# Silu as one ScalarE function in a Mamba mixer, in place of tanh and a VectorE product

**Profile.** The page is one execution under the profiler, slowest core; times in us unless marked ns, Lnnn a source line. Parts: engine busy times, 40 slices in busy tenths (PEclk is TensorE's granted clock), DMA queues, the critical chain, the costliest instruction groups (busy, mean ns, idle before and its releaser), DMA issues.

```text
span 760.7 us, 9795 instructions
## 1 busy us (share of the span) xinstructions
PE 587.6 (77%) x3058; PEld 340.2 (45%) x3058; DVE 610.5 (80%) x976; ACT 473.1 (62%) x725; POOL 582.7 (77%) x494
## 2 busy tenths in 40 slices
PE   2433555769987898779977998689878985998497
PEld 1212213426653464436644565257434653465255
DVE  6878577989888997989898988898898978895152
ACT  3377789787567856776777756886675464341321
POOL 0107899699978998889879996989889978997122
PEclk9665556999999999889997999899999997899699
DMA  8322324234532462336233643233324432431021
GB/s 320 155 83 92 124 93 166 84 92 149 172 128 67 142 221 89 90 130 206 84 105 93 206 144 115 88 124 117 105 90 142 138 105 83 139 122 40 0 84 48
DMA packets 43043, 90.80 MB, mean 119 GB/s; under 512 B 5584, under 2 KB 28496, under 8 KB 41840
## 3 DMA queue, kind: packets, MB, share of 16 engines
q1 hardware_dynamic: 42992, 90.18, 35.5%
HBM read 85.57 MB, written 3.54 MB: 117 GB/s over the span
## 4 chain that ended last, share of the span: by engine, by line
POOL 37%; PE 21%; issue 20%; DVE 10%; ACT 8%; DMA 2%; SPq 1%; POOLq 0%; DVEq 0%; ACTq 0%
POOL hc L1649 19%; POOL work L1668 7%; POOL ya L1657 5%; PE pf L550 5%; PE pf L794 3%; POOL xl L1628 3%; PE pg L550 3%; DVE hs L1304 2%; PE pg L679 2%; PE pf L726 2%; PE pf L711 2%; PE pf L724 2%; DVE stats L1219 1%; ACT xs L900 1%; DVE xc L1246 1%
## 5 line engine op out<-in xcount | busy, mean ns | idle before, releaser
L1304 DVE TENSOR_TENSOR_SCAN hs<-decay,pb 128x512 f32<-128x512 f32 x192 | 234.4, 1221 | 42.3 <-ACT decay L1025 12.9
L1649 POOL TENSOR_TENSOR hc<-hs,cg 128x512 f32<-128x512 f32 x168 | 217.7, 1297 | 29.7 <-DVE hs L1304 29.6
L1657 POOL TENSOR_TENSOR ya<-ya,hc 128x512 f32<-128x512 f32 x144 | 184.1, 1279 | 11.3
L794 PE MATMUL pf<-w,work 128*128 128x192 f32 x576 | 108.1, 331 | 11.4 <-POOL work L1668 11.2
L794 PEld LDWEIGHTS pf<-w,work 128*128 128x128 f32 x576 | 96.5, 191 | 24.9 <-POOL work L1668 16.6
L1668 POOL TENSOR_TENSOR work<-work,cwg 128x512 f32<-128x512 f32 x64 | 81.5, 1274 | 29.9 <-DMA cwg<-cw_home 18.4
L666 PE MATMUL pb<-bc,sel 96*128 96x512 bf16 x128 | 54.4, 427 | 60.0 <-DVE hs L1304 57.6
L1296 DVE TENSOR_TENSOR pb<-pb,ut 128x512 f32<-128x512 f32 x128 | 87.7, 685 | 8.3 <-PE pb L666 8.1
L1025 ACT ACTIVATE decay<-dt,a_neg 128x504 f32<-128x504 f32 x128 | 89.9, 705 | 4.3 <-DVE hs L1304 3.4
L550 PE MATMUL pf<-x_parts,w_hi 128*128 128x512 f16 x240 | 68.7, 397 | 3.9 <-ACT cvt L973 3.9
L1649 POOL TENSOR_TENSOR ya<-hs,cg 128x512 f32<-128x512 f32 x24 | 30.3, 1274 | 50.1 <-DVE hs L1304 37.0
(11 more groups left out here) (216 smaller groups left out, 1159.3 us busy)
## 6 DMA issues: line engine op xcount, KB each, us to landing
cg<-c_home SPq DMA_DIRECT2D x64, 512.0 KB, 3.6
cg<-c_home SPq DMA_DIRECT2D x128, 128.0 KB, 3.8
cwg<-cw_home SPq DMA_DIRECT2D x32, 512.0 KB, 4.1
xs<-in_x_dram SPq DMA_DIRECT2D x7, 1536.0 KB, 7.7
out_dram<-h SPq DMA_DIRECT2D x8, 384.0 KB, 2.6
work<-in_w_dram SPq DMA_DIRECT2D x2, 1152.0 KB, 11.9
xs<-in_x_dram SPq DMA_DIRECT2D x2, 768.0 KB, 6.4
w<-in_w_dram SPq DMA_DIRECT2D x1, 864.0 KB, 14.7
```

The lines of the kernel that those rows point to most:

```text
L794: last = mm(tok_tile(2, tt), eh[k % EH_RING][:, tt * P:(tt + 1) * P], w2[:, e, :], start=False, stop=(k == EX - 1), skip_group_check=True)
L1304: v.tensor_tensor_scan(hs[u % H_RING], decay[u % A_RING], b[:], 0.0, ALU.mult, ALU.add).then_inc(s_h_ready, 1)
L1649: g.tensor_tensor(dst, hs[u % H_RING], cg[slot][:, j, :], ALU.mult).then_inc(s_hc_ready, 1)
L1657: g.tensor_tensor(ya[:, j, :], ya[:, j, :], hc[j], ALU.add).then_inc(s_y_added, 1)
```

**Timings so far.**

| what | value |
| --- | --- |
| time, median of 3 runs (lowest, highest) | 763.68 us (763.01, 763.9) |
| the profiled execution | 762.57 us, span 760.7 us |
| VectorE (DVE) busy | 610.5 us, 80% |
| TensorE (PE) busy | 587.6 us, 77% |
| GpSimd (POOL) busy | 582.7 us, 77% |
| ScalarE (ACT) busy | 473.1 us, 62% |
| granted TensorE clock, mean | 0.878 |

**Reference program.**

```python
xz = einsum('bld,ed->ble', x, in_w) + in_b
x_in, z = split(xz, 2, axis=-1)
x_conv = silu(conv1d(x_in, conv_w, padding=1) + conv_b)
delta = softplus(x_conv @ delta_w.T + delta_b)
B_sel, C_sel = x_conv @ B_proj_w.T, x_conv @ C_proj_w.T
# for t: h = exp(delta*A)*h + delta*B*x ;  y = sum(h*C)
y = (y + x_conv * D_param) * silu(z)
return y @ out_w.T + out_b
```

**Modification.** ScalarE computes silu of the convolution and silu of z straight from PSUM, each as the Silu function with its scale and bias; the VectorE products fall away, and so does ScalarE's scaling of z. The convolution's function moves from slot 3 to slot 4, z's from slot 5 to slot 4, and TensorE's projection of z from slot 4 to slot 3, behind the output projection. A one-element Silu stands ahead of the first chunk's. The product with silu(z) waits for ScalarE by a semaphore of its own.

```diff
-PE_AT = dict(turn1=0, in_x=1, out_proj=(2, 3), in_z=4, ...
+PE_AT = dict(turn1=0, in_x=1, out_proj=(2, 3), in_z=3, ...
-ACT_AT = dict(copy1=0, x_evac=2, conv_tanh=3, ..., xc_high=4, z_evac=5, norm_apply2=5, ...
+ACT_AT = dict(copy1=0, x_evac=2, conv_gate=4, ..., xc_high=4, z_gate=4, norm_apply2=5, ...
-DVE_AT = dict(mixer_out=1, conv=3, conv_gate=4, stats2=4, xc_low=5, z_gate=6, ...
+DVE_AT = dict(mixer_out=1, conv=3, stats2=4, xc_low=5, ...
...
# TensorE, in a slot: z's projection now behind out_proj
-                if pre and slot == PE_AT["in_z"]:
-                    in_z(i + 1)
...
                     if post and slot == PE_AT["out_proj"][half]:
                         out_proj(i - 1, half)
+                if pre and slot == PE_AT["in_z"]:
+                    in_z(i + 1)
...
# ScalarE
-            def z_evac(c):
+            def z_gate(c, par):
                 act.wait_ge(s_pz_done, c + 1)
-                wait(act, s_zs_ready, c)
-                wait(act, s_dt_ready, c)
+                wait(act, s_yg_ready, 2 * (c - 1))
                 for part, dst in enumerate((A, B)):
-                    last = f(zt[:, dst], zh[:, dst], ACT.Tanh, bias=col(col_half, "in_b_z", part),
-                             scale=in_half[:, 0:1])
-                last.then_inc(s_zt_ready, 1)
-
-                act.wait_ge(s_zt_ready, c + 1)
-                for part, dst in enumerate((A, B)):
-                    last = f(zh[:, dst], zh[:, dst], ACT.Identity, bias=col(col_half, "in_b_z", part),
-                             scale=in_half[:, 0:1])
-                last.then_inc(s_zh_ready, 1)
-
-            def conv_tanh(c):
+                    last = f(zs[par][:, dst], zh[:, dst], ACT.Silu, bias=col(cols, "in_b_z", part),
+                             scale=in_unscale[:, 0:1])
+                last.then_inc(s_zs_ready, 1)
+
+            def conv_gate(c, par):
                 act.wait_ge(s_cv2_ready, (c + 1) * 2)
-                wait(act, s_dt_ready, c)
-                f(cvt[:], cv, ACT.Tanh).then_inc(s_cvt_ready, 1)
+                wait(act, s_y_done, c - 1)
+                wait(act, s_ut_ready, c - 1)
+                f(xc[par][:], cv, ACT.Silu, scale=2.0).then_inc(s_xc_ready, 1)
...
# ScalarE, before the first body
-            conv_tanh(0)
+            f(warm[:], neg_half[:, 0:1], ACT.Silu)
+            conv_gate(0, 0)
             xc_high(0, 0)
-            z_evac(0)
+            z_gate(0, 0)
...
# VectorE
-            def conv_gate(c, par):
-
-                dve.wait_ge(s_cvt_ready, c + 1)
-                wait(dve, s_y_done, c - 1)
-                v.scalar_tensor_tensor(xc[par][:], cvt[:], 1.0, cv, ALU.add, ALU.mult).then_inc(s_xc_ready, 1)
...
-            def z_gate(c, par):
-                dve.wait_ge(s_zt_ready, c + 1)
-                dve.wait_ge(s_zh_ready, c + 1)
-                wait(dve, s_yg_ready, 2 * (c - 1))
-                v.scalar_tensor_tensor(zs[par][:], zt[:], 1.0, zh, ALU.add, ALU.mult).then_inc(s_zs_ready, 1)
...
             def mixer_out(c, par):
 
                 dve.wait_ge(s_y_done, c + 1)
+                dve.wait_ge(s_zs_ready, c + 1)
```

More of the change, by code:

```diff
@@ L74 @@
 LATE = 7
-PE_AT = dict(turn1=0, in_x=1, out_proj=(2, 3), in_z=4, delta=(6, 7, 8), turn2=7, gate=8, turn_gate=9,
+PE_AT = dict(turn1=0, in_x=1, out_proj=(2, 3), in_z=3, delta=(6, 7, 8), turn2=7, gate=8, turn_gate=9,
              turn_cw=11, add_h1=11, embed=(19, 20))
 Y_AT = dict(skip=21, sums=22, last_pair=23)
-ACT_AT = dict(copy1=0, x_evac=2, conv_tanh=3, scale_x=(9, 10), xc_high=4, z_evac=5, norm_apply2=5, copy2=7, gate_tanh=8, scores=9,
+ACT_AT = dict(copy1=0, x_evac=2, conv_gate=4, scale_x=(9, 10), xc_high=4, z_gate=4, norm_apply2=5, copy2=7, gate_tanh=8, scores=9,
               delta_evac=8, bc_high=8, bc_mid=10, cw_rows=11, lift_x=(11, 12), shift_x=(13, 14), xc_copy=21, residual=3, finish=23, relu=18, abs=19,
               exp=20, ln=20, norm_apply1=22)
-DVE_AT = dict(mixer_out=1, conv=3, conv_gate=4, stats2=4, xc_low=5, z_gate=6, route_groups=9,
+DVE_AT = dict(mixer_out=1, conv=3, stats2=4, xc_low=5, route_groups=9,
               route_experts=9, bc_rest=9, route_weights=10, bc_parts=10, steps=22, embed_out=21, stats1=21,
@@ L288, in build @@
         s_cv2_ready = sem("cv2_ready")
-        s_cvt_ready = sem("cvt_ready")
         s_xc_ready = sem("xc_ready")
-        s_zh_ready = sem("zh_ready")
-        s_zt_ready = sem("zt_ready")
         s_zs_ready = sem("zs_ready")
@@ L1077, in misc @@
                     finish(i - 1)
-                if pre and slot == ACT_AT["conv_tanh"]:
-                    conv_tanh(i + 1)
+                if pre and slot == ACT_AT["conv_gate"]:
+                    conv_gate(i + 1, 1 - par)
                 if pre and slot == ACT_AT["xc_high"]:
                     xc_high(i + 1, 1 - par)
-                if pre and slot == ACT_AT["z_evac"]:
-                    z_evac(i + 1)
+                if pre and slot == ACT_AT["z_gate"]:
+                    z_gate(i + 1, 1 - par)
                 if post and slot == ACT_AT["norm_apply2"]:
@@ L1387, in misc @@
                     conv(i + 1)
-                if pre and slot == DVE_AT["conv_gate"]:
-                    conv_gate(i + 1, 1 - par)
                 if post and slot == DVE_AT["stats2"]:
@@ L1393, in misc @@
                     xc_low(i + 1, 1 - par)
-                if pre and slot == DVE_AT["z_gate"]:
-                    z_gate(i + 1, 1 - par)
                 if post and slot == DVE_AT["route_groups"]:
@@ L1583, in _ @@
             conv(0)
-            conv_gate(0, 0)
             xc_low(0, 0)
-            z_gate(0, 0)
             expert_peak(1)
```

**Effect.** Change in run time: +2.0%.

The changed kernel took 779.12 us (median of 4 runs, 776.26 to 780.47) against 763.79 us (763.01 to 764.24) before: ratio 1.0197, 95% interval 1.0167 to 1.0227. The change made the kernel about 15 us slower. Its profiled execution took 779.08 us, span 777.2 us.

A forecast was written before the change was run, and what follows sets the result against it. The prediction took the path from TensorE over ScalarE's h1 copy and VectorE to GpSimd, back to back behind xl, as the bound. From 763.79 us, 7 to 8 us in six bodies plus 0 to 1 gave 771.3, range 764.5 to 776.

The forecast's parts named there:

- The direction: Whole kernel: slower, with chance 0.76 of slower, 0.07 of within 0.2%, 0.17 of faster by over 0.2%.
- Silu stands in another table, two loads a body: On ScalarE: silu should stand in another function table than the decays' exponentials, so two loads a body, 1.28 us each.
- ScalarE's chain from the copy of h1 to xh grows by 1.36 us net, and GpSimd's xl starts 1.1 to 1.3 us later: Body's first units: ScalarE does 2.57 us more, 1.21 less; xh ends near 401.95, xl starts 1.1 to 1.3 us later.
- VectorE wins about 1.3 us by its fifth scan (unit 5, counted from 0) and loses it again at the next decay: On VectorE: about 1.3 us won before the fifth scan, lost again because the next decay comes behind both loads.
- Moving z's projection delays nothing: On TensorE: z's projection moved ahead of a broadcast delays nothing that VectorE waits for.
- First body and preamble, 0 to 1 us more: First body and preamble: shorter gating about balances a reload for the softplus, 0 to 1 us more.
- behind xl GpSimd runs back to back, so the rest of the body moves by that amount, 7 to 8 us in six bodies: Behind xl: GpSimd's product and sum run back to back, 2.58 us; later xl moves the rest, 7 to 8 us.

**Why the prediction was wrong.**

The change took silu as one ScalarE function. The main cause of the loss is the two function-table loads that this puts into each body, 1.28 us each in the trace, with a second price through TensorE's clock. With a function that shares the exponentials' table in place of silu, and all else of the change kept, the kernel took 761.53 us against 779.12; and the kernel before with only a one-element Silu added in each body, which forces the two loads, took 784.91.

The direction and the first steps held, the last of them nearly:

- *Silu stands in another table, two loads a body.* Held: 33 loads against 17. On the Trainium skill's page "ScalarE activation tables: per-element evaluation and per-set limits", section "What a function is on this engine", two functions in different sets are one load of 1283 ns apart, and two in one set need none; the trace agrees, with 1283 ns for each and none between tanh and the exponentials.
- *ScalarE's chain from the copy of h1 to xh grows by 1.36 us net, and GpSimd's xl starts 1.1 to 1.3 us later.* Held: in all six bodies xh ended about 1.40 us and xl started about 1.19 us later, counted from that copy.
- *VectorE wins about 1.3 us by its fifth scan (unit 5, counted from 0) and loses it again at the next decay.* Held: that scan came 1.42 us earlier, counted from the copy of h1; the two after it waited 1.52 and 1.43 us for decays.
- *Moving z's projection delays nothing.* Held: with the projection put back the ratio to the kernel before was 1.0198, against 1.0197.
- *First body and preamble, 0 to 1 us more.* A little small: 1.70 us up to the first copy of h1. The sum had no term for what lies behind the six bodies; 2.15 us were lost there.

The step that failed: *behind xl GpSimd runs back to back, so the rest of the body moves by that amount, 7 to 8 us in six bodies.* They lost 12.65 us. I had taken the chain behind xl from the first few units of one body, and followed GpSimd alone. Later in the body GpSimd waits for VectorE's scans: between 20 and 35 us behind the copy of h1 the kernel before has one such wait in each body, of 1.23 to 2.01 us, and the changed kernel has in its three bodies at the lower clock two, of 1.19 to 1.30 and 2.06 to 2.41 us. In the first full body the scans are late because VectorE waits for TensorE, which waits for the same xl and xh and makes the broadcasts and the gate's scores behind them. I had given TensorE's clock no term. The late decays and the late xh and xl broke TensorE's run of matmuls just after its clock had fallen, and the clock stayed at its lower level: 0.50 in three bodies and 0.76 or 0.77 in three, over the stretch 8 to 18 us behind the copy of h1, against 0.76 to 0.93 before. In the first full body the same three matmuls of the gate took 1.46 us instead of 0.82, and VectorE waited 2.00 us for the scores instead of 0.67. The bodies at 0.50 lost 2.81 us each; those at 0.76 or 0.77 lost 1.40 each on average, near the 1.1 to 1.3 that I had forecast.

That the clock takes time beyond xl's delay is shown by useless matmuls in TensorE's gaps. With them the changed kernel took 770.16 us, and in the three bodies where the clock then stayed at 1.00 it gained 1.60 us a body. The loads' own price there, against the same kernel without loads at the same clock, was 1.37 us a body. The same fill in the kernel before brought nothing (765.26 us), but did not hold the clock there. That the loads alone can bring the clock down is shown by the kernel before with the two loads added: 0.50 in five of the six bodies, and a body took 3.7 us longer on average, though xl came only 2.38 us later.

The low clock is not the loads' doing alone. Without loads and without fill it stood at 0.66 to 0.83 in five bodies, and the kernel gained only 1.2 us on the kernel before; with the fill it stood at 1.00 in all six, and the kernel took 756.42 us. So the fill gave about 5 us without loads and about 8 us with them.

Open: why the clock came back in some bodies and not in others of the same kernel. Half of the bodies of the changed kernel had 0.50 and half 0.76 or 0.77, with the same order of work in each. The 1.71 us in the last stretch before the tail were also there without loads and were not followed further.

**What to carry to other kernels.**

Before two instructions are merged into one function, look at which functions stand before and behind it on ScalarE: here a merge that took 12.4 us of work off VectorE brought two table loads a body between exponentials, and lost 15 us. Price a delay on every engine that waits for the delayed tile, in more than one body: here xl was waited for by GpSimd and by TensorE, and where the clock could be held at 1.00 that gave back 1.60 us a body, beside 1.37 that the loads cost at that clock. Here waits that broke TensorE's run when its clock had just fallen cost more than their own length: xl was 1.19 us late, and bodies at the lower clock lost 2.81 us.

**What was not expected of the hardware.**

- Idle time of TensorE had a price that useless work could pay: matmuls that nobody reads, put into TensorE's gaps, took the changed kernel from ratio 1.0197 to 1.0093 and the one without loads from 0.9983 to 0.9915, and cost the kernel before 0.25%.
- A switch of tables cost ScalarE hardly more than the load's 1.28 us: a decay ended at 403.33 us, the load began at 403.35, and silu began at 404.64, 1.31 us behind the decay. The Trainium skill's page "ScalarE: Activation LUTs", section "What ACT_TABLE_LOAD costs", adds a drain of about 1.38 us to each switch; this trace shows none, and the measurement decides.
- Silu ran as fast as tanh: 0.81 us for 128x768 from PSUM, tanh 0.82 us.
